# Delta rule: projections as three f16 products of high and low parts, with the weights split during the second expert block, and the transposes of the triangles moved within the odd units

### What does this kernel compute?

```python
Q = (x @ Wq).reshape(B, T, H, D)
K = (x @ Wk).reshape(B, T, H, D)
V = (x @ Wv).reshape(B, T, H, D)
beta = sigmoid(x @ Wbeta + b_beta)
K = K / maximum(norm(K, axis=-1, keepdims=True), EPS)
def step(W, inp):
    q_t, k_t, v_t, b_t = inp
    err = v_t - einsum('bhij,bhj->bhi', W, k_t)
    W_new = W + b_t[..., None, None] * einsum('bhi,bhj->bhij', err, k_t)
    return W_new, einsum('bhij,bhj->bhi', W_new, q_t)
_, O = lax.scan(step, zeros((B, H, D, D)), (Q, K, V, beta))   # one step per token
return O.reshape(B, T, H * D) @ Wout
```

### What was edited?

The three projection weights are loaded to a staging area (`d_fk`, `d_fq`, `d_fv`); ScalarE scales them by 16 and rounds them to f16, and GpSimd subtracts to get the low f16 part. The activations are split in the same way, a batch at a time, by ScalarE and VectorE (`d_parts`, buffers `d_XS`). Each projection is then three f16 matmuls in one accumulation (`mm3`: high by high, high by low, low by high), and the evictions multiply by 1/16. The weights are split at the start of the second weave of `c_order`. In the odd units `blocks` starts four steps later, and `c_last_vector` issues its first three additions at once. The projection of beta stays f32.

```diff
@@ -1332,7 +1332,7 @@
-        def c_order(lane, route, experts, tail, rows, turn, last, blocks, back):
+        def c_order(lane, route, experts, tail, rows, turn, last, blocks, back, split, parts):
@@ -1340,8 +1340,9 @@
             weave((tail, B_OUT + 10), (both(experts(lane, 0, begun), part(second, 4)), 13))
-            keys = both(rows(lane, 0), later(7, both(turn(lane, 0), both(blocks(lane), both(rows(lane, 1), later(16, turn(lane, 1)))))))
-            weave((both(second, both(experts(lane, 2), experts(lane, 3))), 23), (later(37, keys), 103))
+            first = both(parts(lane, 0), both(rows(lane, 0), later(7, both(turn(lane, 0), blocks(lane)))))
+            keys = both(split(lane), later(30, both(first, both(rows(lane, 1), both(parts(lane, 1), later(14, turn(lane, 1)))))))
+            weave((both(second, both(experts(lane, 2), experts(lane, 3))), 23), (later(2, keys), 103))
             run(back(lane, 0))
@@ -1355,7 +1356,12 @@
         rD = Room(nc, 5124)
-        d_wq, d_wk, d_wv = (rD.take(n, 1024) for n in ("d_wq", "d_wk", "d_wv"))
+
+
+        D_UP = 16.0
+        d_wq, d_wk, d_wv = (rD.take(n, 1024, F16).rearrange("p (k n) -> p k n", k=2) for n in ("d_wq", "d_wk", "d_wv"))
+        d_fq, d_fk, d_fv = (Room(nc, 9508 + 1024 * k).take(n, 1024) for k, n in enumerate(("d_fq", "d_fk", "d_fv")))
+        d_XS = [Room(nc, 3992 + 512 * k).take(f"d_XS{k}", 512, F16).rearrange("p (k n) -> p k n", k=2) for k in range(2)]
         d_wo = rD.take("d_wo", 1024).rearrange("p (a n) -> p a n", a=8)
@@ -1402,7 +1408,7 @@
             s.wait_ge("b_out", 4)
-            for o, i in ((d_wk, "d_wk"), (d_wb, "d_wb"), (d_bb, "d_bb"), (d_wq, "d_wq"), (d_wv, "d_wv"), (d_wo, "d_wo"),
+            for o, i in ((d_fk, "d_wk"), (d_fq, "d_wq"), (d_fv, "d_wv"), (d_wb, "d_wb"), (d_bb, "d_bb"), (d_wo, "d_wo"),
                          (d_ml, "mask_l"), (d_mu, "mask_u"), (d_id, "eye2")):
@@ -1414,12 +1420,56 @@
+        def d_split_gpsimd(p):
+            for k, (w, f) in enumerate(((d_wk, d_fk), (d_wq, d_fq), (d_wv, d_fv))):
+                p.wait_ge("d_wh", k + 1)
+                p.e.tensor_tensor(w[:, 1], f, w[:, 0], ALU.subtract).then_inc(sem("d_wl"), 1)
+
+        def d_split_scalar(a):
+            a.wait_ge("ld_w3", 144)
+            for k, (w, f) in enumerate(((d_wk, d_fk), (d_wq, d_fq), (d_wv, d_fv))):
+                a.e.activation(f, f, ACT.Copy, scale=D_UP).then_inc(*a.step())
+                a.wait_own()
+                copy(a.e, w[:, 0], f).then_inc(sem("d_wh"), 1)
+                yield
+
+        def d_parts_scalar(a, b):
+
+            a.wait_ge("xt_C", b + 1)
+            a.wait_ge("d_qm", 8 * (b - 1))
+            a.wait_ge("d_vm", 8 * (b - 1))
+            copy(a.e, d_XS[b % 2][:, 0], XT[:, cols(b)]).then_inc(sem("d_xh"), 1)
+            yield
+            yield
+
+        def d_parts_vector(v, b):
+
+            yield
+            x = d_XS[b % 2]
+            v.wait_ge("d_xh", b + 1)
+            v.wait_ge("d_qm", 8 * (b - 1))
+            v.wait_ge("d_vm", 8 * (b - 1))
+            v.e.tensor_tensor(x[:, 1], XT[:, cols(b)], x[:, 0], ALU.subtract).then_inc(sem("d_xl"), 1)
+            yield
+
+        def mm3(e, out, left, right):
+
+            mm(e, out, left[0], right[0], stop=False)
+            mm(e, out, left[0], right[1], start=False, stop=False)
+            return mm(e, out, left[1], right[0], start=False)
+
+        def both_parts(x, c):
+            return x[:, 0, c], x[:, 1, c]
+
             t.wait_ge("xt_C", b + 1)
+            t.wait_ge("d_wl", 3)
+            t.wait_ge("d_xl", b + 1)
+            x = d_XS[b % 2]
             if m % 2 == 0:
@@ -1428,7 +1478,8 @@
                 bk = banks.take(t, ("dk", n), 1, "d_sq", n + 1)
-                mm(e, PS[:, bk, :], XT[:, T * b + 128 * c:T * b + 128 * c + 128], d_wk[:, w:w + 512]).then_inc(sem("d_km"), 1)
+                mm3(e, PS[:, bk, :], both_parts(x, slice(128 * c, 128 * c + 128)),
+                    both_parts(d_wk, slice(w, w + 512))).then_inc(sem("d_km"), 1)
                 yield
@@ -1457,13 +1508,14 @@
             a.wait_ge("d_out", 2 * m - 4)
+            a.wait_ge("d_wl", 3)
             for c in range(4):
                 a.wait_ge("d_km", n + 1)
-                copy(e, KV[:, c, 1].rearrange("p h n -> p (h n)"), ps)
+                e.activation(KV[:, c, 1].rearrange("p h n -> p (h n)"), ps, ACT.Copy, scale=1.0 / D_UP)
                 a.wait_ge("d_ss", n - 1)
-                e.activation(d_sqk[n % 2], ps, ACT.Square).then_inc(sem("d_sq"), 1)
+                e.activation(d_sqk[n % 2], ps, ACT.Square, scale=1.0 / D_UP).then_inc(sem("d_sq"), 1)
                 if c == 1 and m % 2 == 0:
@@ -1635,18 +1687,19 @@
             KV, KT, L, X = d_KV[m % 3], d_KT[m % 2], d_L[m % 2], d_XE[u % 2]
-            Q, P, U = d_QT[j], d_PT[j], d_UW[j]
+            Q, P, U, x = d_QT[j], d_PT[j], d_UW[j], d_XS[b % 2]
                 for c in range(2):
-                    n = T * b + 128 * (2 * k + c)
-                    last = mm(e, PS[:, bk, 256 * c:256 * c + 256], XT[:, n:n + 128], d_wv[:, w:w + 256])
+                    n = 128 * (2 * k + c)
+                    last = mm3(e, PS[:, bk, 256 * c:256 * c + 256], both_parts(x, slice(n, n + 128)),
+                               both_parts(d_wv, slice(w, w + 256)))
                 last.then_inc(sem("d_vm"), 1)
                 bk = ringD.take(t, ("dq", u, p), 1, "d_qt", 2 * u + p + 1)
-                mm(e, PS[:, bk, :], d_wq[:, w + 128 * p:w + 128 * p + 128], XT[:, cols(b)]).then_inc(sem("d_qm"), 1)
+                mm3(e, PS[:, bk, :], both_parts(d_wq, slice(w + 128 * p, w + 128 * p + 128)), (x[:, 0], x[:, 1])).then_inc(sem("d_qm"), 1)
@@ -1751,7 +1804,7 @@
                 a.wait_ge("d_qm", 2 * u + p + 1)
-                copy(e, d_QT[j][:, p, :], PS[:, bank["dq", u, p], :]).then_inc(sem("d_qt"), 1)
+                e.activation(d_QT[j][:, p, :], PS[:, bank["dq", u, p], :], ACT.Copy, scale=1.0 / D_UP).then_inc(sem("d_qt"), 1)
@@ -1807,9 +1860,9 @@
                 for c in range(2):
-                    last = e.tensor_tensor(KV[:, 2 * k + c, 0, 4 * j:4 * j + 4, :],
-                                           PS[:, bank["dv", u, k], 256 * c:256 * c + 256].rearrange("p (h n) -> p h n", h=4),
-                                           bc(s[:, c], 64), ALU.mult)
+                    last = stt(e, KV[:, 2 * k + c, 0, 4 * j:4 * j + 4, :],
+                               PS[:, bank["dv", u, k], 256 * c:256 * c + 256].rearrange("p (h n) -> p h n", h=4), 1.0 / D_UP,
+                               bc(s[:, c], 64), ALU.mult, ALU.mult)
                 last.then_inc(sem("d_v"), 1)
@@ -1934,7 +1987,7 @@
-        def d_order(lane, chain, prep, keys, late, first, attend, split, last_c, back, blocks, route, hidden):
+        def d_order(lane, chain, prep, keys, late, first, attend, split, last_c, back, blocks, route, hidden, parts):
@@ -1942,7 +1995,7 @@
                 if u % 2 and u // 2 + 2 < NH:
-                    streams.append((blocks(lane, u // 2 + 2), 24))
+                    streams.append((later(4, blocks(lane, u // 2 + 2)), 24))
                 if u % 2 == 0 and u < 12:
@@ -1951,6 +2004,8 @@
                     streams.append((keys(lane, u // 2 + 2), D_KEYS))
+                if u in (3, 7):
+                    streams.append((later(20, parts(lane, u // 4 + 2)), 24))
                 if u in D_LATE:
@@ -1981,7 +2036,10 @@
         def c_last_vector(v):
-            yield from c_down_vector(v, NB - 1)
+            end = c_down_vector(v, NB - 1)
+            for _ in range(3):
+                next(end)
+            yield from end
...
@@ -2474,6 +2532,7 @@
             d_clear_gpsimd(p)
+            d_split_gpsimd(p)
             for m in range(NH):
```

More of the change, by code:

```diff
@@ L2431, in _ @@
             c_order(t, c_route_tensor, c_experts_tensor, b_tail_tensor(t), lambda t, m: d_rows_tensor(t, m, ring),
-                    lambda t, m: d_turn_tensor(t, m, ring), c_down_tensor, none, none)
+                    lambda t, m: d_turn_tensor(t, m, ring), c_down_tensor, lambda t: later(3, ()), none, lambda t: later(3, ()), lambda t, b: later(2, ()))
             hidden = f_hidden_tensor(t, 0)
             d_order(t, d_chain_tensor, d_prep_tensor, lambda t, m: d_keys(t, d_rows_tensor, d_turn_tensor, m, ringD), d_late_tensor, e_first_tensor,
-                    e_attend_tensor, none, c_last_tensor, none, none, lambda t, b: f_route_tensor(t, b, ringD), hidden)
+                    e_attend_tensor, none, c_last_tensor, none, none, lambda t, b: f_route_tensor(t, b, ringD), hidden, none)
             f_start_tensor(t)
@@ L2447, in _ @@
             c_order(a, c_route_scalar, c_experts_scalar, b_tail_scalar(a), d_rows_scalar, d_turn_scalar, none,
-                    d_first_scalar, d_back_steps_scalar)
+                    d_first_scalar, d_back_steps_scalar, d_split_scalar, d_parts_scalar)
             hidden = f_hidden_scalar(a, 0)
```

(6 more changed lines are left out.)

### Where does the old version spend its time?

One profiled execution on the slowest core, in us unless ns is written; L12 is line 12 of the kernel. 1 busy time (PEld: TensorE's weight loads), 2 busy tenths in 40 slices (PEclk: granted clock), 3 DMA queues, 4 the chain that ended last, 5 costly groups with the idle time before them and its releaser, 6 DMA issues.

```text
span 1789.5 us, 41198 instructions
## 1 busy us (share of the span) xinstructions
PE 1546.2 (86%) x17764; PEld 805.1 (45%) x17764; DVE 1205.5 (67%) x2337; ACT 907.3 (51%) x1258; POOL 665.9 (37%) x705
## 2 busy tenths in 40 slices
PE   5888877799999999999987988789989889898985
PEld 1222222233334333433422544567777778665542
DVE  5878775777875776567454667666666675565766
ACT  1676664467675776577574233344544444333220
POOL 1110110256654655466474004367655576100000
PEclk9999998899999999999999999999999999969998
DMA  4000002222232322223120100000000001100000
GB/s 147 1 1 1 1 1 80 69 69 85 81 98 58 91 69 69 69 85 86 52 69 14 62 1 1 14 15 3 15 15 15 15 3 47 49 2 1 2 12 12
DMA packets 32407, 70.61 MB, mean 39 GB/s; under 512 B 5329, under 2 KB 7057, under 8 KB 31969
## 3 DMA queue, kind: packets, MB, share of 16 engines
q1 hardware_dynamic: 32224, 67.98, 13.1%
HBM read 47.45 MB, written 20.51 MB: 38 GB/s over the span
## 4 chain that ended last, share of the span: by engine, by line
PE 58%; DVE 27%; ACT 7%; issue 5%; POOL 3%; DMA 1%; SPq 0%; DVEq 0%; ACTq 0%; POOLq 0%
PE ps L159 56%; DVE a_MX L371 4%; DVE b_mx L802 3%; PE ps L221 1%; POOL d_XI L1627 1%; POOL d_tmp L1624 1%; DVE d_KV L1519 1%; DVE b_VL L749 1%; POOL b_EL L874 1%; DVE st L165 1%; ACT d_L L162 1%; ACT d_XE L162 1%; DVE sq L200 1%; DVE st L191 1%; DVE X L197 1%
## 5 line engine op out<-in xcount | busy, mean ns | idle before, releaser
L874 POOL TENSOR_TENSOR b_EL<-b_X,b_EH 128x1024 f16<-128x1024 f32 x160 | 341.1, 2133 | 310.8 <-ACT b_EH L162 310.7
L802 DVE TENSOR_REDUCE b_mx<-ps 128x2 f32<-128x666 f32 x256 | 217.1, 848 | 100.0 <-PE ps L159 99.8
L1624 POOL TENSOR_TENSOR d_tmp<-d_G,d_XI 128x31 f32<-128x31 f32 (+15 forms) x248 | 129.2, 521 | 279.7 <-DVE d_G L1555 260.9
L856 ACT ACTIVATE b_X<-ps 128x1024 f32<-128x1024 f32 x160 | 163.8, 1024 | 134.4 <-PE ps L159 133.5
L162 ACT ACTIVATE b_EH<-b_X 128x1024 f16<-128x1024 f32 x160 | 169.1, 1057 | 27.9 <-PE ps L159 16.7
L371 DVE TENSOR_REDUCE a_MX<-ps 128x2 f16<-128x1024 f32 x128 | 155.5, 1227 | 39.4 <-PE ps L159 39.2
L408 ACT ACTIVATE a_E<-ps 128x1024 f32<-128x1024 f32 x128 | 131.2, 1025 | 96.9 <-PE ps L159 96.5
L159 PE MATMUL ps<-b_M,b_S 128*128 128x512 f16 (+1 forms) x768 | 177.6, 385 | 2.0 <-ACT b_X L856 2.0
L1627 POOL TENSOR_TENSOR d_XI<-d_XI,d_tmp 128x31 f32<-128x31 f32 (+15 forms) x248 | 140.1, 565 | 19.4
L159 PE MATMUL ps<-b_Hk,b_Hq 64*128 64x333 f16 x512 | 82.7, 320 | 39.8 <-DVE b_mx L802 36.5
L390 POOL TENSOR_TENSOR a_QS<-a_QS,a_MR 128x512 f16<-128x512 f16 x16 | 18.5, 1155 | 255.4 <-ACT a_MR L162 255.4
(11 more groups left out here) (305 smaller groups left out, 3323.8 us busy)
## 6 DMA issues: line engine op xcount, KB each, us to landing
b_S<-s_xk SPq DMA_DIRECT2D x48, 336.0 KB, 6.4
b_M<-s_xq SPq DMA_DIRECT2D x48, 256.0 KB, 5.0
s_xk<-b_Hk SPq DMA_DIRECT2D x16, 336.0 KB, 2.2
s_xk<-b_Lk SPq DMA_DIRECT2D x16, 336.0 KB, 2.5
s_xq<-b_Hq SPq DMA_DIRECT2D x16, 256.0 KB, 2.0
s_xq<-b_Lq SPq DMA_DIRECT2D x16, 256.0 KB, 2.0
d_XI<-eye SPq DMA_DIRECT2D x8, 512.0 KB, 3.6
f_w<-f_w SPq DMA_DIRECT2D x1, 2048.0 KB, 8.2
```

Source lines behind the costliest of these rows:

```text
L802: v.e.tensor_reduce(out, PS[:, bk:bk + 2, 0:333], AX, ALU.max).then_inc(sem("b_mx"), 1)
L856: a.e.activation(b_X[k % 2], PS[:, bk:bk + 2, :], ACT.Exp, scale=0.125).then_inc(sem("b_ex"), 1)
L874: last = p.e.tensor_tensor(b_EL[k % 6], b_X[k % 2], b_EH[k % 6], ALU.subtract)
L1624: e.tensor_tensor(tm, a, x, ALU.mult).then_inc(*p.step())
```

### What were the times without the change?

| what | value |
|---|---|
| median of 3 runs | 1786.88 us (1786.11 to 1788.91) |
| the profiled execution's own time | 1791.45 us |
| its span | 1789.5 us |
| TensorE (PE) busy | 1546.2 us, 86% |
| VectorE (DVE) busy | 1205.5 us, 67% |
| ScalarE (ACT) busy | 907.3 us, 51% |
| GpSimd (POOL) busy | 665.9 us, 37% |
| chain that ended last, by engine | PE 58%, DVE 27%, ACT 7%, issue 5%, POOL 3%, DMA 1% |
| 1200 to 1300 us: PE, DVE, ACT, POOL busy | 90.33, 62.32, 49.53, 63.24 us |
| 1300 to 1400 us: the same | 89.05, 62.98, 46.38, 56.95 us |
| 1400 to 1500 us: the same | 90.28, 68.06, 48.74, 55.80 us |
| 1500 to 1580 us (80 us): the same | 72.38, 46.74, 29.23, 24.75 us |
| ScalarE, 128x1024 f32 to f16, mean of one (L162, b_EH) | 1057 ns |
| GpSimd, 128x1024 subtraction to f16, mean of one (L874) | 2133 ns |
| ScalarE 128x512 (c_SG), VectorE 128x512 (d_L copy out of PSUM) | 0.60 us, 1.29 us for two |

### Did it help?

Run time stayed within half a per cent, down by 0.41%.

The changed kernel takes 1785.48 us (median of 20 runs, 1781.75 to 1791.03) against 1793.17 us of the kernel before in 20 runs beside it. The ratio is 0.9959, with a 95% interval of 0.9945 to 0.9973: 0.41% or about 7 us faster, where 14 us were forecast. The kernel before had a median of 1786.88 us in the three runs that the forecast starts from, and 1793.17 us in these 20.

A forecast was written before the change was run, and what follows sets the result against it. The prediction took TensorE, busy 89 to 91%, as the engine nearest its limit where the change acts. It summed 1786.9 - 12 (cheaper projections) - 2.5 (earlier additions) - 1.5 (later transposes) + 2 (added passes) = 1773 us, range 1760 to 1784.

The forecast's parts named there:

- an f16 triple is 0.20 us cheaper than an f32 product: Projections of keys, queries and values on TensorE: f16 triple every 0.65 us against about 0.85 us for f32.
- the sum made of it: 0.20 us less for each of 96 key, query and value products on TensorE, 19 us in all.
- TensorE as the engine nearest its limit: From about 1142 to 1620 us, TensorE busy 89 to 91%, VectorE 58 to 68%, ScalarE 37 to 50%.
- 65% of its saving: Of TensorE's 19 us, mostly in the delta rule, about 12 us is realized; the rest turns into waits.
- the earlier additions: Last expert block's additions come up to three steps earlier, cutting TensorE's 6.6 us wait for the normalization: 2.5 us gained.
- GpSimd has room behind them: Triangles' copies and transposes leave the odd units' start; GpSimd idles 125.6 us for seven such transposes: 1.5 us gained.
- the added work: ScalarE, GpSimd and VectorE passes splitting weights and activations, mostly in idle time; 2 us charged, chiefly before the first block's keys.
- The strongest way to the other side: ScalarE's weight passes and later transposes delay expert gates and evictions; only 7 of 19 us realized: 1792 us; slower: chance 0.05.

### Why was the prediction half right?

A unit is four heads of one batch, numbered 0 to 15; "to unit 12" is the stretch from the first values of the delta rule to unit 12's output projection, and the delay is the later start of the triangles' copies and transposes in the odd units.

The main cause of the measured outcome: the change makes the projections cheaper on TensorE by what was counted, but the delta rule does not run at TensorE's pace. VectorE waits for GpSimd's inverse, is slowed by GpSimd's work beside it, and TensorE waits for VectorE; and the experts, where the f16 weights are made, take 6.9 us longer. With half of the inverse left out, the changed kernel took 1737.5 us and the kernel before 1770.5 us: the same change is worth about 32 us there (quotient 0.982) and 7 us here (0.9959).

**That an f16 triple is 0.20 us cheaper than an f32 product was right; the sum made of it was too small.** The triple takes 0.65 us from start to start, the f32 product 0.85 us. But a pair of values takes 0.66 us against 0.96 us, and the prediction priced these 32 pairs at 0.20 us as well. With 0.30 us for them it is 22 us and not 19. TensorE is busy 25.8 us less.

**The step that failed first: TensorE as the engine nearest its limit, so that 65% of its saving, 12 us, would be realized.** With the delay taken out of the change, the timed runs show no gain at all (ratio 1.000, 0.997 to 1.003). One trace of that kernel has the stretch to unit 12 at 371.2 us against 382.3 us before, 11.1 us less, and the earlier additions are part of that: they were counted at 2.5 us, and TensorE's wait for the normalization behind them fell from 6.6 us to 4.6 us. So the 12 us look right by that trace, which is of the fastest of ten executions, and the timed runs do not bear them out. A busy share of 89 to 91% looked like the limit, but with half of the inverse left out the changed kernel's rose from 89% to 95%, and the kernel before gained 26 us as well.

What held TensorE was taken apart in the changed kernel. With half of the inverse left out, the stretch to unit 12 falls from 362.0 to 327.6 us. With the same half left out and nearly as much GpSimd work put back where nothing waits for it, it is 344.1 us. So 17.9 us are the length of the loop through the inverse, 9.0 us of them a single wait in unit 1, and 16.5 us are GpSimd's work beside VectorE. From one start of the transposes to the next, these three kernels take 53.3, 48.2 and 51.5 us.

**The next step that failed: "GpSimd has room behind them, since it idles 125.6 us".** That idle time is not slack. The transposes for one inverse wait for the end of the previous one, and stand in VectorE's order behind its turning back. In the kernel before the inverse was ending just in time; GpSimd's last step of one inverse, and VectorE's turning back:

```profile
1303.60 0.25 POOL L1627 TENSOR_TENSOR d_XI<-d_XI,d_tmp 128x31 f32<-128x31 f32 x1
```

```profile
1304.46 1.23 DVE L1563 STREAM_TRANSPOSE d_XE<-d_XI 128x512 f32<-128x512 f32 x1
```

In four of the five rounds of this kernel the two lie 0.6 to 0.7 us apart. The delayed transposes gave 9.9 us in the stretch to unit 12 when put alone on the kernel before, and not 1.5 us, since the first steps of the chain of states no longer stand behind them on VectorE: without the delay TensorE waits 2.3 us for these at the start of each of the last five odd units that have transposes, and the granted clock falls after most of these waits. But unit 13 begins by turning back the last inverse, which now ended 9.7 us after unit 12's output projection had begun (1517.7 and 1508.0 us), and in the traces that took the time back: 53.2 and 53.3 us with the delay, 43.6 and 43.5 us without it, whatever the projections. This is the changed kernel in unit 13, VectorE first and then TensorE:

```profile
1517.69 1.19 DVE L1615 STREAM_TRANSPOSE d_XE<-d_XI 128x512 f32<-128x512 f32 x1 [7.80 <-POOL d_XI L1679]
```

```profile
1519.56 1.46 PE L159 MATMUL ps<-d_wv,d_XS 128*128 128x256 f16 x6 [4.13 <-DVE d_KV L165]
```

VectorE stands 7.80 us at the inverse, in front of the eviction of the values that TensorE needs. TensorE idles 4.13 us and comes back at the lower of its two clock levels: six products that took 0.82 us at 1511 us now take 1.46 us. The granted clock over unit 13 is 0.78, against 0.88 before. In the timed runs the delay alone on the kernel before still gives 0.35% (ratio 0.9965, 0.994 to 0.9991), and taking it out of the change costs all of the change's 0.41%. So by the timed runs the measured gain comes with the delay, which the prediction put at 1.5 us. The traces of single executions put less on the delay and more on the projections. How much of unit 13's loss recurs in every execution is not settled.

**The term that missed by most in the traces: 2 us for the added work, which cost 6.9 us.** The passes were taken to lie in idle time. Their engines had it, but GpSimd's three subtractions of 2.14 us each held VectorE's small steps of the router: 1.00, 1.76 and 2.02 us in place of 0.16 to 0.22 us. With fills in their place the steps are short again and the first keys start 4.2 us sooner; that kernel took 0.9911 of the time of the kernel before. The Trainium skill, "SBUF — State Buffer", section "Who interferes with whom", says that VectorE and GpSimd hold one pair of ports in turn, for a whole instruction: where VectorE's runs in a two-port mode, and where it has two inputs in SBUF and GpSimd's reads SBUF. The trace agrees: the long steps end within 0.1 us of a subtraction. The rest of the 6.9 us was not tried alone. With half of the inverse left out of both kernels the loss in the experts is 3.9 us, so about 3 us of it go with the first inverse, which runs there; at the first batch's keys TensorE waits 2.06 us for the low part of the activations.

**The strongest way to the other side** was put on ScalarE's six passes and on transposes that delay the evictions. It did not come: with GpSimd's subtractions replaced and ScalarE's passes left, the router is on time, and the later transposes were a gain in the stretch that they act on. The loss in the experts came in good part from GpSimd, which that sentence did not name.

In sum: forecast -12 -2.5 -1.5 +2 = -14 us. The traces show -20.3 us to unit 12 (11.1 us with the delay taken out, 9.2 us more with it) and +9.7 us in unit 13, +6.9 us in the experts, +0.1 us in units 14 and 15 and -1.4 us in the rest, which is -5 us, beside 7 us in the timed runs. The -1.4 us were not looked into. The measured 1785.5 us lies 12.5 us above the 1773 us forecast, and about half of that, 6.3 us, is no step of the argument: the forecast started from the 1786.9 us of three runs of the kernel before, which took 1793.2 us in 20.

### What carries over to other kernels?

Before the time of an engine that is 90% busy is taken for the limit, follow one buffer around the engines: if an engine's idle time ends with work that depends on its own last result, that idle time is a part of a loop and not room, and its period may be the limit. Leaving out half of the suspected member is a cheap test, and doing so with and without a change tells what the change is worth behind it. It removes the member's contention along with its length, so put the same work back where nothing waits for it before you call the loop the cause. Work that is moved onto an idle GpSimd is charged to VectorE's small steps, so put it where VectorE has none on the path.

### What did the runs show of the hardware?

- A VectorE step on 128x4 elements took 1.76 us and one on 128x64 took 2.02 us in place of 0.16 and 0.22 us while GpSimd subtracted 128x1024 elements. A fill of GpSimd does it too, to another kind of step: with the fills a TENSOR_SCALAR on 128x8 took 0.87 us, where the same step took 0.17 us in the changed kernel, just as a subtraction began. The step ends as the fill does:

```profile
1026.86 0.87 DVE L1229 TENSOR_SCALAR c_wt<-c_wt 128x8 f32<-128x8 f32 x1
```

```profile
1026.75 0.95 POOL L1426 MEMSET d_wq<- 128x1024 f16 x1 [1.09 <-ACT d_wq L162]
```

- With half of GpSimd's inverse left out, the stretch to unit 12 took 327.6 us and VectorE was busy 224.1 us of it; with nearly as much GpSimd work put back beside VectorE and nothing waiting for it, 344.1 us and 245.3 us.
- Without the delay of the transposes, after four of five TensorE waits of 2.3 us the granted clock was at its lower level for 3.4 to 10.2 us; with the delay it was there once, for 3.4 us, in the same stretch (1206 to 1508 us).
- Three f16 products of 512 columns in one accumulation took 0.65 us from start to start, one f32 product 0.85 us, both at the full clock.
